# Identity turns ahead of TensorE's work at four places, and four changes of order, in a kernel of attention gated by a quantized FFN

### Which function is being tuned?

```python
def reference(x, w_qkv, w_o, qn_g, qn_b, kn_g, kn_b, wq_gate, s_gate, wq_up, s_up, wq_down, s_down):
    # x [2, 1024, 512]; 16 heads of 128, 4 kv heads; hidden 1408; the quantized weights are int32
    xn = layernorm(x)
    q, k, v = split(xn @ w_qkv.T)            # q 16 heads, k and v 4 heads
    q = rope(layernorm(q) * qn_g + qn_b)
    k = rope(layernorm(k) * kn_g + kn_b)
    attn = softmax(causal(q @ k.T / sqrt(128))) @ v
    s = attn @ w_o.T
    W = lambda wq, scale: (wq - 128.0) * scale[:, None]
    h = silu(xn @ W(wq_gate, s_gate).T) * (xn @ W(wq_up, s_up).T)
    g = silu(h @ W(wq_down, s_down).T)
    return x + s * g
```

### What does the change do?

28 transposes of the identity are put ahead of TensorE's first turn, and 12, 13, 16 and 10 of them at four other points of its order (`warm`): into banks that hold nothing yet. ScalarE does one small Identity activation before it waits for the first weight. The rstd of the first four x tiles is computed for two tiles at a time, and VectorE's order there changes with it. In chunk 5 the verdict comes ahead of the statistics of the next x tile, and its copy to an integer ahead of the gating. The down product of the last chunk does its passes with the high half of h for all four tiles first, and waits for the low half only before the others.

```diff
--- before.py
+++ after.py
@@ -47,6 +47,7 @@
 
 
 SLOTS = TG * NC
+WARM = 28
 JUDGED = 6
 WEIGHTS = [("g", 0), ("u", 0)] + [w for c in range(1, NC) for w in (("g", c), ("u", c), ("d", c - 1))] + [("d", NC - 1)]
 STAGED = QKV_TILES + H
@@ -106,6 +107,7 @@
         sd_row = sb("sd_row", [P, DIM])
         s_col = sb("s_col", [P, 2, NC])
         ident = sb("ident", [P, P])
+        primed = sb("primed", [P, 1])
         stats = sb("stats", [P, TPG, 6])
         moments = sb("moments", [P, TPG, 2])
         veps = sb("veps", [P, TPG])
@@ -236,7 +238,8 @@
                 pool.tensor_tensor(hT[:, n % H_RING, 1, :], hf[:, n % H_RING, :], hT[:, n % H_RING, 0, :],
                                    ALU.subtract).then_inc(hlo_done, 1)
 
-            rstd_of(0, TPG)
+            for k in range(0, TPG, 2):
+                rstd_of(k, 2)
             for s in range(SLOTS):
                 if s == 0:
                     low_of_h(s)
@@ -317,8 +320,6 @@
 
         def act_program(act):
             def high_of_weight(i):
-                if i == 0:
-                    act.wait_ge(consts_zero, 5)
                 act.wait_ge(raw_in[raw_slot(i)], 16 * raw_uses(i))
                 act.activation(weight_place(i, 0), raw_tile(i).bitcast(I32), ACT.Identity,
                                bias=minus_zero_point[:, :], scale=1.0).then_inc(hi_done, 1)
@@ -375,6 +376,8 @@
                 for j in staged:
                     high_of_staged(j)
 
+            act.wait_ge(consts_zero, 5)
+            act.activation(primed[:, :], minus_zero_point[:, :], ACT.Identity, bias=minus_zero_point[:, :], scale=1.0)
             highs(weights_in(-1)[:2], [])
             for k in range(TPG):
                 high_of_x(k)
@@ -481,15 +484,17 @@
 
             for t in range(TPG):
                 dve.sem_inc(g_out[t], 16)
-            for k in range(TPG):
+            for k in range(0, TPG, 2):
                 stats_of(k)
-                if k:
-                    moments_of(k - 1)
-            moments_of(TPG - 1)
-            for k in range(TPG):
-                norm_of(k)
-            for i in weights_in(-1)[:2]:
-                low_of_weight(i)
+                stats_of(k + 1)
+                moments_of(k)
+                moments_of(k + 1)
+            norm_of(0)
+            norm_of(1)
+            low_of_weight(weights_in(-1)[0])
+            norm_of(2)
+            norm_of(3)
+            low_of_weight(weights_in(-1)[1])
             for k in range(TPG):
                 low_of_x(k)
             for i in weights_in(-1)[2:6]:
@@ -503,18 +508,18 @@
                 weights, staged = weights_in(s), staged_in(s)
                 if c == 1 and g > 0:
                     scale_y(g - 1)
+                if s == JUDGED - 1:
+                    judge()
                 for k in tiles_turned(s + 2):
                     stats_of(k)
                 lows(weights[:2], staged[:1])
                 for k in tiles_turned(s + 2):
                     moments_of(k)
                 if s == JUDGED - 1:
-                    judge()
+                    dve.wait_ge(counted, 1)
+                    dve.tensor_copy(wide[:, :], prep[:, 0:1]).then_inc(wide_done, 1)
                 if s > 0:
                     gated(s)
-                if s == JUDGED - 1:
-                    dve.wait_ge(counted, 1)
-                    dve.tensor_copy(wide[:, :], prep[:, 0:1]).then_inc(wide_done, 1)
                 for k in tiles_turned(s + 1):
                     norm_of(k)
                 lows(weights[2:], staged[1:])
@@ -562,16 +567,20 @@
             def down(n, low_weights):
 
                 g, c = divmod(n, NC)
-                pe.wait_ge(hlo_done, n + 1)
+                pe.wait_ge(hhi_done if n == SLOTS - 1 else hlo_done, n + 1)
                 if g == 0:
                     pe.wait_ge(lo_done, weight_count("d", c))
                 if c == 0 and g > 0:
                     pe.wait_ge(yscaled, g * TPG)
                 passes = ((0, 0), (0, 1), (1, 0)) if low_weights else ((0, 0), (1, 0))
-                for t in range(TPG):
-                    for at, (hp, wp) in enumerate(passes):
-                        last = pe.matmul(y[:, t, :], hT[:, n % H_RING, hp, t * P:(t + 1) * P], wdT[:, c, wp, :],
-                                         start=c == at == 0, stop=c == NC - 1 and at == len(passes) - 1)
+                products = [(t, hp, wp) for t in range(TPG) for hp, wp in passes]
+                if n == SLOTS - 1:
+                    products = [(t, hp, wp) for high in range(2) for t in range(TPG) for hp, wp in passes if hp == high]
+                for at, (t, hp, wp) in enumerate(products):
+                    if n == SLOTS - 1 and (t, hp) == (0, 1):
+                        pe.wait_ge(hlo_done, n + 1)
+                    last = pe.matmul(y[:, t, :], hT[:, n % H_RING, hp, t * P:(t + 1) * P], wdT[:, c, wp, :],
+                                     start=c == 0 and (hp, wp) == passes[0], stop=c == NC - 1 and (hp, wp) == passes[-1])
                 last.then_inc(down_done, 1)
 
             def chunk(n, low_weights):
@@ -591,6 +600,8 @@
                     chunk(n, low_weights)
                 down(SLOTS - 1, low_weights)
 
+            for n in range(WARM):
+                pe.transpose(prep[:, 0:P], ident[:, :], ident[:, :])
             for k in range(TPG):
                 turn(k)
             for n in range(JUDGED):
@@ -665,7 +676,7 @@
 
 
 PE_OPENING = order("""
-qkv0 qkv1 qkv2 qkv3 turn0 S0.0 S0.1 S0.2 S0.3 turn1 qkv4 T0.0 S1.0 S1.1 S1.2 S1.3 turn2 qkv5 S2.0 T1.0 PV0.0
+qkv0 qkv1 qkv2 warm12 qkv3 turn0 warm13 S0.0 S0.1 S0.2 S0.3 warm16 turn1 qkv4 T0.0 S1.0 S1.1 S1.2 S1.3 turn2 qkv5 S2.0 T1.0 PV0.0
 S2.1 qkv6 PV1.0 S2.2 T1.1 turn3 S2.3 out0 S3.0 S3.1 PV1.1 T2.0 S3.2 qkv7 PV2.0 S3.3 T2.1 T2.2 turn4 out1 S4.0
 PV2.1 S4.1 T3.0 T3.1 turn5 S4.2 PV2.2 T3.2 T3.3 S4.3 PV3.0 S5.0 PV3.1 S5.1 PV3.2 S5.2 T4.0 T4.1 PV3.3 out2 turn6
 T4.2 T4.3 PV4.0 S5.3 T4.4 PV4.1 PV4.2 S6.0 PV4.3 S6.1 T5.0 T5.1 PV4.4 S6.2 T5.2 T5.3 PV5.0 PV5.1 S6.3 T5.4 T5.5
@@ -707,7 +718,7 @@
 T3.3 S5.0 S5.1 PV3.0 S5.2 PV3.1 PV3.2 T4.0 T4.1 out0 S5.3 PV3.3 turn6 T4.2 T4.3 out1 T4.4 PV4.0 PV4.1 S6.0 S6.1
 PV4.2 PV4.3 T5.0 T5.1 PV4.4 out2 T5.2 T5.3 S6.2 PV5.0 PV5.1 S6.3 T5.4 turn7 T5.5 PV5.2 out3 PV5.3 S7.0 PV5.4
 PV5.5 T6.0 T6.1 out4 S7.1 T6.2 T6.3 PV6.0 PV6.1 T6.4 PV6.2 PV6.3 S7.2 T6.5 T6.6 S7.3 out5 PV6.4 T7.0 PV6.5 PV6.6
-T7.1 T7.2 PV7.0 T7.3 T7.4 PV7.1 PV7.2 T7.5 PV7.3 T7.6 PV7.4 T7.7 PV7.5 PV7.6 PV7.7 out6 out7
+T7.1 T7.2 PV7.0 T7.3 T7.4 PV7.1 PV7.2 T7.5 PV7.3 T7.6 PV7.4 T7.7 PV7.5 PV7.6 PV7.7 out6 warm10 out7
 """)
 
 
@@ -1369,6 +1380,13 @@
 
             for it, kind, a in walk(PE_ORDER):
                 slot = slot_of.get((it, kind, a))
+                if kind == "warm":
+                    n, = a
+                    pe.wait_ge(ffn.yscaled, TG * TPG)
+                    if it > 0:
+                        pe.wait_ge(ptlo_done, B * HKV * BLOCKS)
+                    for k in range(n):
+                        pe.transpose(t_ps[:, 0, 0:P], ident[:, :], ident[:, :])
                 if slot is not None:
                     wait_for_slot((it, kind, a))
                 if kind == "qkv":
```

### What does the profiler show before the change?

How to read it: one execution, slowest core, us unless ns; L and a number is a source line. 1 busy time by engine, 2 the same in 40 slices (tenths; PEclk the granted TensorE clock), 3 DMA queues, 4 the chain that set the end, 5 groups by cost and what they waited for, 6 DMA issues and landing times.

```text
span 1338.4 us, 21119 instructions
## 1 busy us (share of the span) xinstructions
PE 1297.1 (97%) x6982; PEld 1109.5 (83%) x6982; DVE 997.4 (75%) x2475; ACT 769.7 (58%) x1668; POOL 566.2 (42%) x601
## 2 busy tenths in 40 slices
PE   6999999997899999999999999999999999999998
PEld 5777888876788888888888988888888888878876
DVE  6935453127988787878788989897887878687986
ACT  6734443225665666666566655665576657566663
POOL 1222222226634553544445535544454545245531
PEclk9999999998999999999999999999999999999999
DMA  8458775430242371137213733452244225312432
GB/s 271 147 197 299 272 272 195 118 95 9 70 120 64 64 199 63 25 87 198 48 31 98 227 96 108 131 148 64 48 134 119 48 64 166 95 25 64 116 112 81
DMA packets 117455, 160.15 MB, mean 120 GB/s; under 512 B 18529, under 2 KB 68193, under 8 KB 116833
## 3 DMA queue, kind: packets, MB, share of 16 engines
q1 hardware_dynamic: 117344, 158.77, 39.6%
HBM read 120.86 MB, written 37.88 MB: 119 GB/s over the span
## 4 chain that ended last, share of the span: by engine, by line
PE 84%; DVE 9%; issue 3%; ACT 2%; POOL 1%; DMA 1%; SPq 0%; DVEq 0%; ACTq 0%; POOLq 0%
PE s_ps L1402 13%; PE a_ps L1427 13%; PE s_ps L1385 12%; PE y_ps L1442 12%; PE gu L558 10%; PE t_ps L1416 8%; PE s_ps L1386 6%; PE y L573 5%; PE s_ps L1393 2%; DVE pT L1329 1%; DVE pbuf L1322 1%; DMA wqkvT_scratch<-stage 1%; DVE lb L1336 0%; DVE gbuf L441 0%; DVE yacc L1351 0%
## 5 line engine op out<-in xcount | busy, mean ns | idle before, releaser
L1402 PE MATMUL s_ps<-keys,q 128*128 128x384 f32 (+5 forms) x1152 | 249.1, 347 | 7.4 <-DVE keys L1309 3.6
L1385 PE MATMUL s_ps<-wT,xt 128*128 128x512 f32 x672 | 238.9, 397 | 0.0
L1242 ACT CAST pT<-t_ps 128x512 fp32r<-128x512 f32 x288 | 163.4, 587 | 128.9 <-PE t_ps L1416 114.3
L1329 DVE TENSOR_TENSOR pT<-t_ps,pT 128x512 fp32r<-128x512 f32 x288 | 194.9, 685 | 42.7 <-ACT pT L1242 42.3
L1402 PEld LDWEIGHTS s_ps<-keys,q 128*128 128x128 f32 x1152 | 194.7, 189 | 32.9 <-DVE least L1322 5.3
L1322 DVE CUSTOM_DVE_ANT_0 pbuf<-s_ps,hide 128x128 f32<-128x128 f32 (+7 forms) x256 | 191.3, 750 | 39.5 <-PE s_ps L1402 37.4
L1230 ACT ACTIVATE pbuf<-pbuf,least 128x128 f32<-128x128 f32 (+7 forms) x256 | 199.0, 782 | 12.6 <-DVE least L1322 12.6
L1386 PE MATMUL s_ps<-wT,xt 128*128 128x256 f32 x672 | 188.2, 280 | 0.0
L1442 PE MATMUL y_ps<-woT,aT 128*128 128x512 f32 x768 | 187.1, 393 | 0.9 <-DVE yacc L1347 0.9
L1427 PE MATMUL a_ps<-pT,v_low 128*128 128x512 f32 x624 | 173.9, 399 | 0.3 <-DVE lb L1336 0.3
L1442 PEld LDWEIGHTS y_ps<-woT,aT 128*128 128x128 f32 x768 | 142.3, 188 | 30.2 <-issue 1.3
(11 more groups left out here) (131 smaller groups left out, 2078.5 us busy)
## 6 DMA issues: line engine op xcount, KB each, us to landing
xt<-xT_scratch SPq DMA_DIRECT2D x56, 512.0 KB, 4.2
wT<-wqkvT_scratch SPq DMA_DIRECT2D x48, 512.0 KB, 7.3
woT<-woT_scratch SPq DMA_DIRECT2D x32, 512.0 KB, 6.0
lb<-l_scratch SPq DMA_DIRECT2D x64, 256.0 KB, 4.5
wqkvT_scratch<-stage SPq DMA_DIRECT2D x24, 512.0 KB, 3.5
xT_scratch<-xT SPq DMA_DIRECT2D x4, 2048.0 KB, 7.1
woT_scratch<-stage SPq DMA_DIRECT2D x16, 512.0 KB, 3.0
raw<-in_wqkv SPq DMA_DIRECT2D x24, 256.0 KB, 3.9
```

Source lines behind the costliest of these rows:

```text
L1242: act.copy(pT[:, k % PT_RING, 0, :], t_ps[:, k % 2, :]).then_inc(pthi_done, 1)
L1329: dve.tensor_tensor(pT[:, k % PT_RING, 1, :], t_ps[:, k % 2, :], pT[:, k % PT_RING, 0, :], ALU.subtract).then_inc(ptlo_done, 1)
L1385: pe.matmul(s_ps[:, slot, 0:REP * D], lhs, wT[:, wp, c, 0:REP * D], start=first, stop=final)
L1402: last = pe.matmul(s_ps[:, slot, part * 512:part * 512 + width], q_place(it, u, qp)[:, h, :], keys[:, it % 2, kp, part * width:(part + 1) ...
```

### What were the times without the change?

| what | value |
|---|---|
| time, median of 3 | 1340.37 us |
| the profiled execution's own time, its span | 1340.15 us, 1338.4 us |
| TensorE matmul busy | 1297.1 us, 97% |
| VectorE, ScalarE, GpSimd busy | 997.4, 769.7, 566.2 us |
| TensorE idle from 40 to 80 us | 2.96 us |
| TensorE busy, VectorE busy, clock, 310 to 320 us | 4.70, 7.45 us, 0.79 |
| TensorE busy, VectorE busy, clock, 320 to 330 us | 9.28, 5.88 us, 0.87 |
| VectorE busy, 345 to 375 us | 29.73 of 30 us |
| rstd of the first four x tiles (GpSimd, 4 columns) | 7.86, 1.02 us |
| statistics of an x tile, its moments (VectorE) | 0.68 us; 0.15 and 0.17 us |
| turn of an x tile at 54.05 (4 transposes), next step's start | 54.41 us |
| first turn of heads at 309.83 (5 transposes) | 0.71 us |
| TensorE idle before qkv3 (305.56), before the first scores (312.62) | 1.93 us, 2.08 us |
| out6 (12 matmuls), the last step but one | 1327.05, 2.77 us |
| out7 (12 matmuls), the last step | 1330.67, 3.02 us |

### What was predicted before the run?

TensorE was taken to bound the kernel, 97% busy over the span. The gains 3.3 + 0.9 + 0.9 + 1.7 + 0.2 = 7.0 us gave 1333.4 us, range 1330.0 to 1337.6.

### What happened to the run time?

The kernel now needs 0.63% less time.

The changed kernel took 1330.18 us (median of four runs, 1328.67 to 1333.27), the kernel before 1340.42 us beside it: a ratio of 0.9937, 95% interval 0.9916 to 0.9957, so 10.2 us less. Measured again later, it took 1330.91 us (1329.05 to 1331.73) against 1338.19 us, a ratio of 0.9949 (0.9937 to 0.9962). The first profiled execution took 1333.27 us, the slowest of its four; its span is 1331.5 us.

A forecast was written before the change was run, and what follows sets the result against it.

The forecast's parts named there:

- Opening: Kernel start: 28 identity turns raise the clock, 2.1 us; rstd pairs and earlier table load, 2.0 us; 3.3 us carried.
- Verdict: TensorE's 1.03 us wait for any_low: stats and moments (0.68 and 0.3) leave its path, 0.9 us gained.
- Last down product: It waited 1.00 us for GpSimd's low half; its four high matmuls now fill that, 0.9 us gained.
- Opening of the attention: 12, 13 and 16 identity turns fit their gaps; about 2.1 us lost to idle time and slow matmuls, 1.7 us carried.
- End: Ten turns in a 0.85 us gap before a product that took 3.02 instead of 2.77 us: 0.2 us gained.

### Why the prediction came out as it did

The forecast was 7.0 us less, from five places, with a range that ends at 10.4 us less; measured were 10.2 us less at first and 7.3 later. The direction was right, and the announced parts by themselves came close: with all of them, but xT back at its old address, the kernel took 1332.35 us against 1340.04, 7.7 us less. That closeness is partly luck. The sum lacked a term, two of its terms were empty, and others gave more than forecast.

**The main cause has two parts.** One is the announced change: 7.7 us as just said. In that kernel's profile 4.7 us are there at the seventh chunk, and another 2.2 between the first projection and the first transposes of weights (31.7 us instead of 33.9); the 1.7 us between the two are nearly all a fall of the clock in the kernel before's profile, at about 70 us. The identity turns are one part of it: with all 79 left out, and xT moved, the kernel took 1333.31 us, 4.9 less than before (1338.19) and 2.4 more than with them on the same chip, on intervals that overlap.

The other was in nobody's sum: the early activation needed a one-column tile, and its allocation moved xT, the moving operand of all gate and up products, from 32 bytes past a multiple of 64 to a multiple of 64. The matmuls then follow each other in 227 ns instead of 234. An unused column of that kind, added to the kernel before and nothing else, made it 3.5 us faster (1336.51 against 1340.04; ratio 0.9977, interval 0.9966 to 0.9989), and in the profiles 4.1 us lie between the seventh chunk and the first projection (220.0 us with xT at its old address, 215.9 with it moved). The prediction read the diff for its instructions and not for its allocations. Why the 32 bytes matter was not tested.

**Opening: 4.1 us, of which 3.3 carried on.** The step had two halves. The first: pairs of rstd and an earlier table load (1.28 us of ScalarE, at 7.06 us before and at 0.73 in the changed kernel) bring the first gate product forward by 2.0 us. Without any identity turn it started at 12.67 instead of 14.02, 1.35 us earlier. The norms of the first pair of tiles started 1.74 us earlier (7.17 against 8.91), but those of the second pair only 0.50 us (9.33 against 9.83), as GpSimd's rstd for them took 1.43 us. With the turns, where the clock held, the product started at 11.78 to 12.34, near the forecast, as the transposes of the x tiles then ran at the upper level too.

The second half: the 28 turns leave the clock up when the x tiles come, for 2.1 us. No run shows a term of 2.1 us: where the clock held, the gate product took 2.2 us less than in the kernel before. That this kernel ran it at the lower level is told by its time alone, 5.20 us, as the granted column has 1.00 over it. The clock held in three of four profiles (the gate product 2.97 to 3.03 us instead of 5.2) and failed in the first profile of the changed kernel: the clock was up by the end of the turns and down again from 11.1 to 18.0 us. Of four profiles without these turns one, the kernel before with only the unused column, had the clock up too (2.97 us). So that the turns hold it is likely, but not proven. Two executions of one program, the changed kernel, differed here: 5.05 us in the first profile and 2.97 in the second.

That 3.3 of the 4.1 us carry on was the author's estimate, from VectorE and ScalarE being nearly full between 22 and 60 us; in the kernel before they were busy for 35.88 and 32.78 of these 38 us.

Where the clock held and xT stood as before, 4.4 us were there at the second chunk (17.45 against 21.84) and 4.7 at the seventh (64.48 against 69.19), where opening and verdict together were forecast at 4.2. In both profiles of the changed kernel itself it was worse: GpSimd's subtraction for the second chunk took 3.25 us instead of 1.45 beside VectorE's operations, TensorE waited 2.50 and 2.03 us for it instead of 0.65, and the granted clock was 0.50 for 3.4 us behind both waits. That was bad luck and not the change's order, as four other kernels with the same order on these two engines had 1.45 or 1.46 us. With the 28 turns left out the whole kernel took 1330.85 us, 0.7 us more than with them in the first timing and 0.1 us less than in the second, which is not clear of the spread.

**Verdict: 0.9 us.** The step was that TensorE no longer waits 1.03 us for the verdict. No such wait shows in five of the six profiles with the new order, and 0.58 us in the one without the 28 turns. Yet the stretch from the second to the seventh chunk took 46.7 and 46.3 us in the kernel without the 28 turns and the one without any, and 46.9 with the unused column alone: only 0.3 and 0.6 us less. In that stretch lies a second gap, behind the down product that follows the verdict, where TensorE reads the verdict and branches. It was 1.50 us with the unused column alone, and 2.10 and 2.36 in those two. Without that gap they took 44.6 and 44.0 us against 45.4, 0.9 and 1.5 us less. So the mechanism and the size hold up to the verdict, and the gap behind it, 1.40 to 2.87 us in the eight profiles, took part of it back. What sets its length is left open.

**Last down product: 0.9 us. This step failed.** Its four high matmuls do fill the wait for the low half; 16 matmuls ran without a gap. But TensorE's first projection also waits for `hide`, the last of the constants that GpSimd builds for the attention, and GpSimd builds them after that same low half:

```profile
284.65 0.29 POOL L1154 TENSOR_SCALAR_AFFINE_SELECT ident<-ident 128x128 f32<-128x128 f32 x1
284.90 0.30 POOL L1157 TENSOR_SCALAR_AFFINE_SELECT rotated<-rotated 128x128 f32<-128x128 f32 x1
285.26 0.29 POOL L1160 CAST hide<-rotated 128x128 bf16<-128x128 f32 x1
```

(GpSimd alone, 284 to 287 us, changed kernel.) The projection starts at 285.61 after a wait of 1.04 us on that cast, and after one of 1.03 or 1.04 us in the five other profiles with this order. From the start of the low half to the projection it was 290.88 - 287.34 = 3.54 us before and 285.61 - 282.03 = 3.58 us after. The wait of 1.00 us was moved from before the down product to behind it. In the kernel before, the same cast ended 0.05 us before the projection, under the down product, and so never showed as a wait (GpSimd alone, 283 to 300 us):

```profile
290.54 0.29 POOL L1149 CAST hide<-rotated 128x128 bf16<-128x128 f32 x1
```

**Opening of the attention: 1.7 us carried.** This step held, in the trace. The step was that identity turns in the gaps keep the second turn of heads and the projection behind it from running at the lower level. From the first projection to the first transposes of weights the four profiles with the 41 turns took 31.7 to 32.5 us, the four without 33.4 to 35.4; the means, 32.1 and 34.1, are 1.9 us apart. (The 35.4, with only these 41 left out, holds a second fall of the clock, granted 0.50 from 297.9 to 301.3 us; without it the means are 1.5 apart.) The turn and the matmuls behind it were at the upper level (0.77 and 0.40 us) in the changed kernel; in two of the four the clock fell during the 16 turns instead (granted 0.50 from 306.6 to 310.0 us and from 307.7 to 311.1), and they took 3.2 and 3.3 us, and the work behind them was mostly spared (the turn of heads took 0.71 and 1.04 us, 1.33 before). The turns were longer than forecast and still fitted. The forecast's 1.1, 1.2 and 1.4 us come from 0.36 us for the four transposes at 54.05 us, which is the time to the start of the next product; those four started 109 ns apart, and so did the identity turns. In the changed kernel the 12, 13 and 16 took 1.47, 1.58 and 1.94 us, and TensorE still waited 0.63, 0.66 and 0.79 us before the step behind them; only where the clock fell were the 16 longer than their gap. VectorE's full stretch did start earlier, by as much as T0.0, 7.3 us: in the changed kernel VectorE was busy for 29.73 of the 30 us from 337.7 to 367.7. From there to the end nothing was taken back: 1014.0 us with the 41 turns, 1014.2 with only these left out. The 1.7 us were the author's estimate; the means give 1.5 to 1.9. The times are less clear: without these 41 turns alone the kernel took 1330.55 us, 0.4 more than with them in the first timing and 0.4 less than in the second, while without any of the 79 it took 1333.31 us against 1330.91. What a single group is worth in the median is left open.

**End: 0.2 us.** The step was that ten turns ahead of the last product, out7, bring it from 3.02 us to the 2.77 of out6, the product before it. Nothing came: out7 took 3.00 us after ten turns and 3.01 before, and from the start of out6 to that of out7 it was 3.8 us in both. There was little to gain: the 2.77 us were out6's piece of the chain that ended last, which starts 0.17 us behind out6 itself, and the timeline has 2.91 us for out6, at a granted clock of 1.00 for both.

### What carries over to other kernels?

Read a diff for its allocations too: a new small tile, here one column, can move everything allocated behind it (here by 32 bytes), and a change that seems to speed up code that it doesn't touch is first compared with the old addresses put back. Where one wait is to be filled or removed, ask which other condition of the next step ends just behind it; here one that ended 0.05 us before the step took the whole gain. Filler matmuls held TensorE's clock only in part of the executions, and without them it held in one too, so judge them over several profiles of both kernels, and by the stretch in question rather than by one total.

### What did the runs show of the hardware?

- The 128x512 matmuls of gate and up followed each other in 234 or 235 ns and took 395 to 396 ns with xT, their moving operand, at 196192 in SBUF (32 bytes past a multiple of 64), against 227 and 389 ns with it at 196224 (a multiple of 64), all at a granted clock of 1.00; weight loads took 188 ns in both. No other address was run, and this is for one pattern, xT's four pieces of 128 columns.
- GpSimd's 128x512 subtraction took 1.45 us where the VectorE operation beside it took 1.76, and 3.25 us where each of VectorE's took 0.69. Which of the two took longer differed between executions whose starts agree within 0.01 us: in the second chunk GpSimd in two profiles of eight, and two chunks later in two others (3.28 us at 46.20 and at 49.31 us), where TensorE's own low-half wait in the second chunk was 0.7 us.
- The granted clock was 0.50 in stretches that differed between two executions of one program: in the first 60 us from 11.1 to 18.0 and from 38.4 to 41.9 us in one, only from 36.9 to 40.3 us in the other. In the kernel before it was 0.50 from 70.0 to 73.4 us, behind 1.93 us of idle time; behind 2.10 and 2.36 us at the same place in two other kernels it stayed 1.00, and behind 2.87 us in a third it was 0.50 from 65.8 to 69.2 us.
